# A decoder layer in one kernel: part of the 128x128 transposes of activations moved from TensorE to VectorE, and the weight pieces of the FFN moved to a later stage

## The chip, the cores and the metric

The kernel runs on one core of a Trainium2 chip. A core has TensorE (PE, matrix products, results in PSUM banks), VectorE (DVE), ScalarE (ACT), GpSimd (POOL) and SyncE (SP), which here only issues DMAs. The metric is the device time of one launch in microseconds (us), lower is better. Three runs of the kernel before took 669.89, 670.21 and 670.47 us; their median, 670.21 us, is the time before.

## The reference

One post-norm decoder layer in fp32 on x of 4 x 512 x 512 (batch, token, feature) with a context of 4 x 512 x 256:

```python
q, k, v = silu(x @ Wq), silu(x @ Wk), silu(x @ Wv)      # 16 heads of 32
o = lightning_attn(q, k, v, log_decay)                   # linear attention, chunks of 128 tokens, decay per head
gate = (x @ Wg1) @ Wg2
o = o * sigmoid(gate); o = o * rsqrt(mean(o*o per head) + 1e-5) * norm_w
x1 = layernorm(x + o @ Wo)
query, key = ctx @ Wq2.T + bq, ctx @ Wk2.T + bk          # 256 -> 128
x2 = layernorm(x1 + x1 @ softmax(query @ key.T).T)       # einsum('bln,bmn->blm', x1, attention)
h = silu((x2 @ fp8(gate_w)) * gate_scale) * ((x2 @ fp8(up_w)) * up_scale)   # 512 -> 1536
out = layernorm(x2 + (h @ fp8(down_w)) * down_scale)
```

## The kernel before, in words

Every fp32 operand of a large product is split into two parts, hi and lo, of a shorter type, and a product is three matmuls (hi by hi, lo by hi, hi by lo). ScalarE writes the hi part and VectorE subtracts it for the lo part. A product needs the features of an activation on the partitions, while DRAM holds the tokens outermost. So x, the context and x1 are loaded with 128 tokens on the partitions, and TensorE turns each 128x128 block by a matmul with the identity: x at L1291 (16 a batch), context and x1 at L703 (8 and 16 a batch). The results stand in PSUM, from where ScalarE (L1205, L603) and VectorE (L1465, L828) make hi and lo.

The five engines run the same list of stages, written out by hand, each engine its share of every stage; semaphores join them, and each engine works strictly in the order of the list. The parts are `first_batch_start` (weights, decay masks, x of batch 0), a hardware loop of three passes over `heads(i, i+1)` and `outputs_and_values(i, i+1)`, then `last_batch`, then the FFN.

- `heads(b, nb)`: four groups g of four heads. Per group: scores on TensorE (L1341), times the decay on VectorE (`probs`, L1480), the projections q and k of the next group (L1305), the sums with v and with the running state (`values`, L1270 and L1275, in four chunks c), the gate (TensorE L1368, ScalarE `gt` L1242), `gated` on VectorE (L1506, then a 32x32 block transpose L1510, squares on ScalarE, a sum L1515, L1517), `norm_factors` on GpSimd (L1141, L1143), and a group later `turned_back` (VectorE L1522) and `ot` (hi on ScalarE L1248, lo on VectorE L1526). In g=2 the x of the next batch is turned and split between the values.
- `outputs_and_values(b, nb)`: v of the next batch (L1316) with the low-rank gate product g1 (L1325) between its parts, then the output projection (L1385), the layernorm to x1, and the store of x1 to DRAM (L1024).
- `last_batch`: attention of batch 3, with the cross-attention of batch 0 (`X` stages) between its stages.
- FFN: per batch 12 tiles of gate and up products (L767), 4 tiles of down products (L781), and in 16 slots (`X_STAGES`) the cross-attention of the next batch (products L688, transposes L703).

`prep(b, r)`, r = 0 to 8 for each batch, prepares a piece of the FFN weights (rounding to fp8 values): a DMA issued by SyncE at L1020, two "magic" operations on VectorE (L1456, L1459), an addition (L1118) and a subtraction (L1124) on GpSimd. There are two buffers, so the load of piece r waits until GpSimd has finished piece r-2. SyncE also works through the list in order.

## Time and profile before

| | value |
|---|---|
| time, median of 3 runs | 670.21 us (669.89 to 670.47) |
| the profiled execution: time / span | 667.85 us / 666.1 us |
| PE busy | 628.8 us (94%) |
| DVE busy | 423.2 us (64%) |
| POOL busy | 339.2 us (51%) |
| ACT busy | 212.7 us (32%) |
| mean granted TensorE clock, 1 = 2.4 GHz | 0.989 |

The span is the time from the first to the last recorded instruction of the profiled execution. Busy time is summed for each engine; overlapping engines are each counted. A pass of the loop takes about 70 us (35 to 106, 106 to 176, 176 to 247 us of the trace), the last batch runs from 247 to about 330 us, and each of the periods of the FFN from there on takes 84.9 us.

### The profile page before, as it was taken

The page shows a single profiled execution, that of the slowest core. Times are in us where ns is not written, and L with a number is a line of the kernel's source. Part 1 is how long each engine was busy: PE and PEld are TensorE (multiplying, and loading weights), DVE is VectorE, ACT ScalarE, POOL GpSimd, SP SyncE. Part 2 cuts the span into 40 slices and gives each one's busy share as a digit, 9 for nine tenths or more (in the row PEclk, how much of TensorE's full clock was granted, in tenths as well). Part 3 has the DMA queues.
Part 4 walks back from the last instruction along what each step waited for, and adds up shares of the span by engine and source line. Part 5 has one row for each costly group of instructions (what it writes and reads, how often), then busy time and mean ns, then how long its engine had stood idle before and what let it go on. Part 6 is the DMA issues. An engine that isn't in the chain of part 4 may idle for free.

```text
span 666.1 us, 11933 instructions
## 1 busy us (share of the span) xinstructions
PE 628.8 (94%) x4508; PEld 401.6 (60%) x4508; DVE 423.2 (64%) x752; ACT 212.7 (32%) x426; POOL 339.2 (51%) x339
## 2 busy tenths in 40 slices
PE   3999999999999999867999999999999999999996
PEld 2876677666866686646855565455555555544444
DVE  3648857786678757788767755376545675535334
ACT  5433420343034312343624521145211452113310
POOL 1958765778466955766534232352233432326333
PEclk9999999999999999997989999999999999999999
DMA  6513312321204124410050011110110000001001
GB/s 205 142 50 96 90 39 94 95 94 47 94 25 164 31 72 104 143 65 16 22 185 1 0 33 32 47 47 0 31 32 31 31 0 0 0 16 48 0 1 63
DMA packets 29390, 38.18 MB, mean 57 GB/s; under 512 B 8880, under 2 KB 13232, under 8 KB 29360
## 3 DMA queue, kind: packets, MB, share of 16 engines
q1 hardware_dynamic: 27584, 37.25, 17.7%
q10 hardware_dynamic: 1776, 0.53, 0.3%
q8 instruction: 18, 0.29, 0.2%
q14 instruction: 12, 0.10, 0.1%
HBM read 29.39 MB, written 8.39 MB: 57 GB/s over the span
## 4 chain that ended last, share of the span: by engine, by line
PE 73%; DVE 16%; ACT 4%; issue 3%; DMA 1%; POOL 1%; DVEq 0%; ACTq 0%; POOLq 0%; SPq 0%
PE bank L767 22%; PE bank L781 12%; PE bank L688 9%; PE bank L1305 8%; PE bank L1385 6%; PE bank L1316 5%; PE bank L703 3%; DVE probs L1480 3%; DVE magic L1459 2%; DVE magic L1456 2%; PE bank L1341 1%; DVE ogt L1510 1%; PE bank L1270 1%; DVE og L1506 1%; PE bank L1325 1%
## 5 line engine op out<-in xcount | busy, mean ns | idle before, releaser
L767 PE MATMUL bank<-x2t_hi,wgu 128*128 128x512 f16 x384 | 146.7, 382 | 0.8 <-DVE fu L924 0.8
L767 PE MATMUL bank<-x2t_lo,wgu 128*128 128x512 f16 x384 | 146.6, 382 | 0.0
L582 POOL TENSOR_TENSOR fu_lo<-fu,fu_hi 128x512 f16<-128x512 f32 x48 | 55.8, 1163 | 135.1 <-ACT fu_hi L648 135.0
L781 PE MATMUL bank<-wdn,fu_hi 128*128 128x512 bf16 (+1 forms) x204 | 73.5, 367 | 0.0
L781 PE MATMUL bank<-wdn,fu_lo 128*128 128x512 bf16 (+1 forms) x204 | 73.5, 366 | 0.0
L654 ACT ACTIVATE th<-bank,tanh_scale 128x512 f32<-128x512 f32 x48 | 33.0, 688 | 120.4 <-PE bank L767 120.4
L1141 POOL TENSOR_TENSOR rs<-ss_e,neg_half 128x16 f32<-128x16 f32 x16 | 48.9, 3055 | 34.7 <-DVE ss_e L1517 34.7
L767 PEld LDWEIGHTS bank<-x2t_hi,wgu 128*128 128x128 f16 x384 | 37.7, 98 | 47.5 <-issue 4.6
L767 PEld LDWEIGHTS bank<-x2t_lo,wgu 128*128 128x128 f16 x384 | 37.8, 98 | 42.3 <-issue 1.1
L1118 POOL TENSOR_TENSOR raw<-raw,magic 128x512 f32<-128x512 f32 x36 | 50.4, 1401 | 17.7 <-DVE magic L1459 17.7
L919 DVE SCALAR_TENSOR_TENSOR tu<-th,bank 128x512 f32<-128x512 f32 x48 | 32.9, 686 | 35.6 <-ACT th L654 35.6
L924 DVE SCALAR_TENSOR_TENSOR fu<-bank,fuse_scale,tu 128x512 f32<-128x512 f32 x48 | 36.0, 751 | 15.3 <-PE bank L767 15.0
L1480 DVE TENSOR_TENSOR probs<-bank,decay 128x512 f32<-128x512 f32 x64 | 39.7, 682 | 4.0 <-PE bank L1341 4.0
L962 DVE TENSOR_TENSOR y<-bank,down_b 128x512 f32<-128x512 f32 x15 | 10.4, 692 | 45.1 <-PE bank L781 45.1
L551 POOL TENSOR_TENSOR ve<-mv,eps_tile 128x1 f32<-128x1 f32 x32 | 9.8, 308 | 56.8 <-DVE mv L941 40.9
L648 ACT ACTIVATE fu_hi<-fu 128x512 f16<-128x512 f32 x48 | 29.9, 622 | 13.2 <-DVE fu L924 13.2
L1124 POOL TENSOR_TENSOR wgu<-raw,magic 128x512 f32 (+1 forms) x24 | 31.1, 1297 | 3.8 <-POOL raw L1118 3.3
L781 PEld LDWEIGHTS bank<-wdn,fu_hi 128*128 128x128 f16 x204 | 20.0, 98 | 21.4 <-issue 0.8
L1305 PE MATMUL bank<-xt_hi,wq_hi 128*128 128x512 f32 x64 | 27.2, 425 | 5.6 <-DVE wq_lo L1398 5.6
L781 PEld LDWEIGHTS bank<-wdn,fu_lo 128*128 128x128 f16 x204 | 20.0, 98 | 20.6
L1526 DVE TENSOR_TENSOR ot_lo<-og,ot_hi 128x512 fp32r<-128x512 f32 x16 | 20.3, 1268 | 12.9 <-ACT ot_hi L1248 12.9
L590 POOL TENSOR_TENSOR y<-y,x2k 128x512 f32<-128x512 f32 x15 | 19.0, 1267 | 17.0 <-DVE y L962 17.0
(191 smaller groups left out, 1425.8 us busy)
## 6 DMA issues: line engine op xcount, KB each, us to landing
xy<-in_x_dram SPq DMA_DIRECT2D x32, 256.0 KB, 4.4
x_scratch<-xy SPq DMA_DIRECT2D x16, 256.0 KB, 2.2
x1n<-x_scratch SPq DMA_DIRECT2D x16, 256.0 KB, 2.9
out_dram<-y SPq DMA_DIRECT2D x16, 256.0 KB, 2.0
raw<-in_L_ffn_gate_w_dram SPq DMA_DIRECT2D x12, 256.0 KB, 2.8
raw<-in_L_ffn_up_w_dram SPq DMA_DIRECT2D x12, 256.0 KB, 2.8
raw<-in_L_ffn_down_w_dram SPq DMA_DIRECT2D x12, 256.0 KB, 2.7
cn<-in_ctx_dram SPq DMA_DIRECT2D x4, 512.0 KB, 4.0
```

The costliest lines, as they stand in the source:

```text
L582: nc.gpsimd.tensor_tensor(fu_lo[:, f, :], fu[:, f % 2, :], fu_hi[:, f, :], ALU.subtract).then_inc(flo_done, 1)
L654: nc.scalar.activation(th[:, f % 2, :], bank[f % 2][:], ACT.Tanh, scale=tanh_scale[:, f:f + 1]).then_inc(th_done, 1)
L688: mm = nc.tensor.matmul(out_, a(k), bb(k), start=(k == 0 and q == 0), stop=(k == len(ks) - 1 and q == 2))
L767: mm = nc.tensor.matmul(bank[first_bank + f % 2][:], wgu[:, w, k, f * P:(f + 1) * P], xt[:, k, :], start=(k + q == 0), stop=(k == K - 1 an ...
L781: mm = nc.tensor.matmul(bank[4 + t % 2 + h][:, cols], fa[:, f, t * P:(t + 1) * P], wdn[:, f, cols], start=(f + q == 0), stop=(f == FT - 1 ...
L924: nc.vector.scalar_tensor_tensor(out=fu[:, f % 2, :], in0=bank[2 + f % 2][:], scalar=fuse_scale[:, f:f + 1], in1=tu[:, f % 2, :], op0=ALU. ...
L1118: nc.gpsimd.tensor_tensor(piece, piece, magic[:, r % 2, :], ALU.add).then_inc(raw_added, 1)
L1141: nc.gpsimd.tensor_tensor(rs[:, g, :], ss_e[:, g, :], neg_half[:], ALU.pow).then_inc(rs_ready, 1)
L1305: mm = nc.tensor.matmul(bank[n % 2][:], wt["w" + name][:, k, g * P:(g + 1) * P], xt[:, k, :], start=(k + i == 0), stop=(k == K - 1 and i = ...
L1316: mm = nc.tensor.matmul(bank[n % 2][:], xt[:, k, t * P:(t + 1) * P], wt["wv"][:, k, :], start=(k + i == 0), stop=(k == K - 1 and i == 2))
L1385: mm = nc.tensor.matmul(bank[6 + c % 2][:], ot[:, k, c * P:(c + 1) * P], wt["wo"][:, k, :], start=(k + i == 0), stop=(k == K - 1 and i == 2))
L1480: nc.vector.tensor_tensor(probs[:, :, j, :], bank[SC_BANK[j]][:].rearrange("p (c s) -> p c s", c=C), decay[:, g, j, :].unsqueeze(1).to_bro ...
```

## The change

1. **Loads by blocks.** x of batches 1 to 3, the context and x1 of batches 1 to 3 are loaded so that each 32x32 block of features and tokens lands on the partitions that it needs: one DMA writes 32 partitions, 16 runs of 32 floats (128 bytes) in each, 64 KB. x takes 16 such DMAs a batch where it took 4, the context 8 where it took 1, x1 16 more (x1 is still loaded in the old form too, for the residual addition). VectorE then turns the 32x32 blocks in place, one operation for 128 partitions x 512: stages `x_turn` (4 a batch), `ctx_turn` (2) and `x1_turn` (4). TensorE has no transposes of them left, and hi and lo are made from SBUF. Batch 0 keeps the old way.
2. **Weight pieces.** In the loop g=2 has no `prep` left, g=3 ends with piece 4 in place of 6, and pieces 5, 6, 7, 8 are in the output stage, which had 7 and 8. The last batch is moved in the same way.
3. **Gate.** `gate` comes after `values` c=1, ahead of `ot`, where it came ahead of c=3. g1 comes after v tile 1 instead of after v tile 0.
4. **Start.** The DMA of `ldb` (log_decay) is the first on ScalarE's queue; `ldp` is copied from it by VectorE in place of four DMAs; four of the sixteen decay masks stand between the second and the third tile of x and twelve behind x, where eight stood ahead of it; VectorE makes hi and lo of wv.
5. **Cross-attention.** The context stage of the FFN's slots comes two slots later, x1 in slots 5 to 8. `load_ctx(1)` is issued inside the last batch, and so is `load_x1(1)`.

```diff
@@ views and loads of x
+    x_blocks = x.rearrange("b (r s) (k q e) -> b k q s r e", s=HD, q=J, e=HD)
+    ctx_blocks = ctx_in.rearrange("b (r s) (k q e) -> b q s k r e", s=HD, q=J, e=HD)
-                def load_x(b, t):
-                    sp.wait_ge(x1_stored[t], 16 * b)
-                    sp.dma_start(xy[:, t, :], x_t[b * C + t]).then_inc(x_loaded[t], 16)
+                def load_x_blocks(b):
+                    for t in range(C):
+                        sp.wait_ge(x1_stored[t], 16 * b)
+                    for k in range(K):
+                        for q in range(J):
+                            sp.dma_start(xyb[q * HD:(q + 1) * HD, k, :].rearrange("s (r e) -> s r e", e=HD),
+                                         x_blocks[b, k, q]).then_inc(x_blocks_loaded[k], 16)
@@ heads
-                    if g in (1, 3):
-                        st.append(("prep", b, (2, 5)[g // 2]))
+                    if g == 1:
+                        st.append(("prep", b, 2))
                     st.append(("k",) + later)
                     if g >= 1:
                         st.append(("turned_back", b, g - 1))
+                    if g == G - 2 and nb is not None:
+                        st += [("x_turn", nb, k) for k in range(2, K)]
                     for c in range(C):
                         if g == G - 2 and nb is not None:
                             st.append(("x", nb, c))
-                        if c == C - 1:
+                        st.append(("values", b, g, c))
+                        if c == 1:
                             st.append(("gate", b, g))
-                        st.append(("values", b, g, c))
                         if c == 1 and g >= 1:
                             st.append(("ot", b, g - 1))
-                    st += [("gated", b, g), ("k_turned",) + later, ("norm_factors", b, g), ("prep", b, (1, 3, 4, 6)[g])]
+                    st += [("gated", b, g), ("k_turned",) + later, ("norm_factors", b, g)]
+                    if g != 2:
+                        st.append(("prep", b, (1, 3, None, 4)[g]))
+                    if g == 1 and nb is not None:
+                        st += [("x_turn", nb, k) for k in range(2)]
@@ outputs_and_values
-                return [("v", nb, 0), ("g1", nb), ("v", nb, 1), ("prep", b, 7),
-                        ("v", nb, 2), ("turned_back", b, g), ("ot", b, g), ("v", nb, 3), ("out", b, 0), ("stats", b, 0), ("prep", b, 8),
+                return [("v", nb, 0), ("prep", b, 5), ("v", nb, 1), ("g1", nb), ("prep", b, 6),
+                        ("v", nb, 2), ("turned_back", b, g), ("ot", b, g), ("v", nb, 3), ("prep", b, 7),
+                        ("out", b, 0), ("stats", b, 0), ("prep", b, 8),
...
@@ the cross-attention's slots in the FFN
-            X_STAGES = [[("ctx",)], [], [("qk",)], [("en", 0, 1), ("soft", 0, 1)], [("x1t", 0, 1)],
-                        [("en", 2, 3), ("soft", 2, 3)], [("x1t", 2, 3)],
-                        [("at", 0, 1)], [("at", 2, 3)], [("xm", 0)], [("xm", 1)], [("xm", 2), ("xm", 3)],
-                        [("x2t", 0, 1)], [("x2t", 2, 3)], [], []]
+            X_STAGES = [[], [("ctx_turn",)], [("ctx",)], [("qk",)], [("en", 0, 1), ("soft", 0, 1)], [("x1_turn", 0)],
+                        [("en", 2, 3), ("soft", 2, 3), ("x1_turn", 1), ("x1t", 0)],
+                        [("at", 0, 1), ("x1_turn", 2), ("x1t", 1)],
+                        [("at", 2, 3), ("x1_turn", 3), ("x1t", 2), ("x1t", 3)], [("xm", 0)], [("xm", 1)],
+                        [("xm", 2), ("xm", 3)], [("x2t", 0, 1)], [("x2t", 2, 3)], [], []]
@@ VectorE
+                    elif name == "x_turn":
+                        k = a[0]
+                        dve.wait_ge(x_blocks_loaded[k], 16 * J * b)
+                        nc.vector.transpose(xyb[:, k, :], xyb[:, k, :]).then_inc(x_turned, 1)
                     elif name == "x":
                         t = a[0]
                         dve.wait_ge(xth_done, b * C + t + 1)
+                        if not isinstance(b, int):
+                            nc.vector.tensor_tensor(xt_lo[:, t, :], xyb[:, t, :], f32v(xt_hi[:, t, :]), ALU.subtract
+                                                    ).then_inc(xt_done, 1)
+                            return
@@ TensorE, q and k
                         for k in range(K):
+                            if name == "q" and g == 0 and not first_batch:
+                                pe.wait_ge(xt_done, xt_read(b, k))
...
@@ the start
-                return [("setup", 0, 0), ("masks", 0, 0), ("masks", 0, 1), ("x", 0, 0), ("x", 0, 1), ("x", 0, 2),
-                        ("x", 0, 3), ("setup", 0, 1), ("setup", 0, 2), ("masks", 0, 2), ("masks", 0, 3), ("setup", 0, 3),
+                return [("setup", 0, 0), ("setup", 0, 1), ("x", 0, 0), ("x", 0, 1), ("masks", 0, 0), ("setup", 0, 2),
+                        ("x", 0, 2), ("x", 0, 3), ("masks", 0, 1), ("masks", 0, 2), ("masks", 0, 3), ("setup", 0, 3),
...
```

On VectorE, around the change from g=1 to g=2 inside the loop, the list before has the sum of the squares, the two magic operations of piece 3 (`magic`) and then the products with the decay (`probs`):

```order
L1515 TENSOR_REDUCE ss_raw<-osq 128x16
L1517 TENSOR_SCALAR ss_e<-ss_raw 128x16
L1455 REGISTER_ALU
L1456 TENSOR_SCALAR magic<-raw 128x512
L1458 REGISTER_ALU
L1459 TENSOR_SCALAR magic<-magic 128x512
L1480 TENSOR_TENSOR probs<-bank,decay 128x4x128 x4
```

After the change:

```order
L1615 TENSOR_REDUCE ss_raw<-osq 128x16
L1617 TENSOR_SCALAR ss_e<-ss_raw 128x16
L1548 REGISTER_ALU
L1549 TENSOR_SCALAR magic<-raw 128x512
L1551 REGISTER_ALU
L1552 TENSOR_SCALAR magic<-magic 128x512
L1556 ISA
L1557 STREAM_TRANSPOSE xy<-xy 128x512 x2
L1580 TENSOR_TENSOR probs<-bank,decay 128x4x128 x4
```

The two turns of x (`xy<-xy`, with the wait ahead of them as an ISA row) have come between the magic operations and `probs`.

On VectorE in the output stage, before: the magic operations of piece 6, the split of g1 (`g_st`), those of piece 7, then `turned_back` (`og<-ogt`) and the split of the attention's last group (`ot_lo`):

```order
L1456 TENSOR_SCALAR magic<-raw 128x512
L1458 REGISTER_ALU
L1459 TENSOR_SCALAR magic<-magic 128x512
L1468 REGISTER_ALU
L1470 TENSOR_TENSOR g_st<-bank,g_st 32x512
L1455 REGISTER_ALU
L1456 TENSOR_SCALAR magic<-raw 128x512
L1458 REGISTER_ALU
L1459 TENSOR_SCALAR magic<-magic 128x512
L1522 STREAM_TRANSPOSE og<-ogt 128x512
L1526 TENSOR_TENSOR ot_lo<-og,ot_hi 128x512
```

After the change, from the magic operations of piece 5 on:

```order
L1548 REGISTER_ALU
L1549 TENSOR_SCALAR magic<-raw 128x512
L1551 REGISTER_ALU
L1552 TENSOR_SCALAR magic<-magic 128x512
L1569 REGISTER_ALU
L1571 TENSOR_TENSOR g_st<-bank,g_st 32x512
L1548 ISA
L1549 TENSOR_SCALAR magic<-raw 128x512
L1551 REGISTER_ALU
L1552 TENSOR_SCALAR magic<-magic 128x512
L1622 STREAM_TRANSPOSE og<-ogt 128x512
L1626 TENSOR_TENSOR ot_lo<-og,ot_hi 128x512
```

The split of g1 has a whole piece on either side as before, but the pieces are 5 and 6 instead of 6 and 7, and piece 4 is the one just ahead of these rows.

On ScalarE at the start, before: the DMAs of the first weights, `ldb`, `ldp`, then eight decay masks ahead of the hi parts of x (`xt_hi`):

```order
L1164 DMA wdn<-in_L_attn_Wq_dram 128x4x128
L1164 DMA wgu<-in_L_attn_Wk_dram 128x4x128
L1166 DMA ldb<-in_L_attn_log_decay_dram 128x16
L1169 DMA ldp<-in_L_attn_log_decay_dram 32x4x1 x4
L1195 ACT_TABLE_LOAD
L1195 ACTIVATE decay<-osq,ldb 128x128 x8
L1205 ACTIVATE xt_hi<-bank 128x4x128 x4
```

After the change:

```order
L1254 DMA ldb<-in_L_attn_log_decay_dram 128x16
L1257 DMA wdn<-in_L_attn_Wq_dram 128x4x128
L1257 DMA wgu<-in_L_attn_Wk_dram 128x4x128
L1294 ACT_TABLE_LOAD
L1294 ACTIVATE xt_hi<-bank 128x4x128 x2
L1279 ACTIVATE decay<-osq,ldb 128x128 x4
L1294 ACTIVATE xt_hi<-bank 128x4x128 x2
L1279 ACTIVATE decay<-osq,ldb 128x128 x12
```

`ldb` has moved to the front, the four DMAs of `ldp` are gone, and the hi parts of the first two tiles of x no longer stand behind a decay mask.

## Rows read from the trace of the kernel before

**Rows 1.** The page's part 4, the chain that ended last, share of the span by engine
```profile
PE 73%; DVE 16%; ACT 4%; issue 3%; DMA 1%; POOL 1%; DVEq 0%; ACTq 0%; POOLq 0%; SPq 0%
```

**Rows 2.** The waits of TensorE over the whole span: us in total, times, longest us
```profile
PE bank L1351 <- ACT gt L1242: 4.7, 11, 1.4
...
PE bank L1325 <- ACT kn L1236: 2.6, 3, 0.9
PE bank L703 <- DMA cn<-in_ctx_dram: 1.6, 1, 1.6
...
PE bank L688 <- DVE ct_lo L828: 1.4, 2, 0.7
```

**Rows 3.** The timeline of PE, one block of transposes (start us, us)
```profile
407.39 1.04 PE L703 MATMUL bank<-ident,x2n 128*128 128x128 f32 x8
408.26 0.38 PE L781 MATMUL bank<-wdn,fu_hi 128*128 128x512 bf16 x1
```

**Rows 4.** The chain of the first 30 us (start us, us, what)
```profile
1.87 5.34 DMA ldb<-in_L_attn_log_decay_dram
...
11.53 2.48 DVE xt_lo L1465 x4
```

**Rows 5.** The timeline of PE, the last transposes of x of batch 0
```profile
8.50 1.11 PE L1291 MATMUL bank<-ident,xy 128*128 128x128 f32 x4 [0.42 <-DMA xy<-in_x_dram]
```

**Rows 6.** The timeline of DVE, the split of a weight of the start
```profile
13.94 0.42 DVE L1396 CAST wq_hi<-wdn 128x512 fp32r<-128x512 f32 x1
14.39 0.69 DVE L1398 TENSOR_TENSOR wq_lo<-wdn,wq_hi 128x512 fp32r<-128x512 f32 x1
```

**Rows 7.** The timeline of DVE, second pass of the loop, group g=2
```profile
132.69 0.43 DVE L1459 TENSOR_SCALAR magic<-magic 128x512 f32<-128x512 f32 x1
133.04 2.48 DVE L1480 TENSOR_TENSOR probs<-bank,decay 128x512 f32<-128x512 f32 x4
...
142.10 0.71 DVE L1510 STREAM_TRANSPOSE ogt<-og 128x512 f32<-128x512 f32 x1
```

**Rows 8.** The chain there, the projection k ahead of the values
```profile
133.09 2.95 PE bank L1305 x12
```

**Rows 9.** The timeline of SyncE's queue, the issues of x
```profile
128.38 1.91 SPq L990 DMA_DIRECT2D xy<-in_x_dram  x4
```

**Rows 10.** The DMA view of one microsecond at the start, 19 to 20
```profile
DMA packets 1020, 0.24 MB, mean 238 GB/s; under 512 B 950, under 2 KB 967, under 8 KB 1020
```

**Rows 11.** The same view, 20 to 21
```profile
DMA packets 572, 0.13 MB, mean 129 GB/s; under 512 B 541, under 2 KB 541, under 8 KB 572
```

**Rows 12.** One line's DMAs of 64 KB with 128-byte runs, from issue to landing
```profile
DMA to landing us min/median/max: 2.6/3.8/9.9
```

**Rows 13.** The timeline of POOL, second pass, around the output stage
```profile
156.38 3.05 POOL L1141 TENSOR_TENSOR rs<-ss_e,neg_half 128x16 f32<-128x16 f32 x1 [0.70 <-DVE ss_e L1517]
159.51 1.05 POOL L1143 TENSOR_TENSOR ogt<-ogt,rs 128x512 f32<-128x512 f32 x1
160.52 1.47 POOL L1118 TENSOR_TENSOR raw<-raw,magic 128x512 f32<-128x512 f32 x1
162.19 1.29 POOL L1124 TENSOR_TENSOR wdn<-raw,magic 128x512 f32 x1 [0.20 <-POOL raw L1118]
```

**Rows 14.** The chain there, the output projections
```profile
166.66 10.88 PE bank L1385 x48
```

**Rows 15.** The page's part 6, the load of a weight piece
```profile
raw<-in_L_ffn_down_w_dram SPq DMA_DIRECT2D x12, 256.0 KB, 2.7
```

**Rows 16.** The timeline of DVE, the last of the attention's splits
```profile
165.13 1.63 DVE L1526 TENSOR_TENSOR ot_lo<-og,ot_hi 128x512 fp32r<-128x512 f32 x1 [2.23 <-ACT ot_hi L1248]
```

**Rows 17.** The timeline of DVE, batch 3
```profile
300.16 1.29 DVE L828 TENSOR_TENSOR x1t_lo<-bank,x1t_hi 128x512 fp32r<-128x512 f32 x2 [1.18 <-ACT x1t_hi L603]
```

**Rows 18.** Busy time of one period of the FFN: us, PE, PEld, DVE, ACT, POOL, clock
```profile
414.90:499.80 84.90, 84.21 (x410) 46.63 (x408) 47.82 (x83) 25.65 (x47) 29.61 (x36) 1.00 0.10 31
```

**Rows 19.** The same view of a stretch of batch 3 behind an idle TensorE
```profile
299.00:309.00 10.00, 6.29 (x26) 5.49 (x27) 7.76 (x16) 5.34 (x12) 7.78 (x5) 0.52 0.10 26
```

More of the change, by code:

```diff
@@ L430, in first_x, with xp_use @@
                 return isinstance(b, int) and b == 0
+            TURNS = [CT + k for k in range(KC)] + [x1t_use(t) for t in range(C)]
+            LATER = [n for n in range(XP_FIRST) if n not in TURNS]
+            def xp_use(b, n):
+                if first_x(b):
+                    return n
+                return XP_FIRST + XP_LATER * (b - 1) + LATER.index(n)
             def xp(b, n):
@@ L1044, in stage @@
                         if not isinstance(b, int):
-                            for t in range(C):
-                                load_x(b + 1, t)
+                            load_x_blocks(b + 1)
                         else:
@@ L1413, in set_up @@
                         nc.vector.tensor_copy(ramp_p[:], ramp_pi[:]).then_inc(ramps_done, 1)
+                        dve.wait_ge(ldb_loaded, 16)
+                        for j in range(J):
+                            r = slice(j * HD, (j + 1) * HD)
+                            nc.vector.tensor_copy(ldp[r, :], ldb[r, :].rearrange("p (g j) -> p g j", j=J)[:, :, j]
+                                                  ).then_inc(ldp_ready, 1)
                     elif part == 1:
```

220 lines of the change are left out of this document (141 added, 79 removed).

## The prediction

> **What bounds the kernel now.** I read the chain that ended last first: 73% of the span is TensorE's and 16% VectorE's [rows 1]. So time on TensorE counts wherever VectorE is not late, and stretches of the attention hang on VectorE. Next I read TensorE's waits [rows 2]: 4.7 us before the turn of k for ScalarE's `gt`, 2.6 us before g1 (three times 0.87, one in each pass of the loop), 1.6 us for the first context, 1.4 us for `ct_lo`. Then came the timelines of single places: the start, the groups g=1 to g=3 of the loop, the output stage, batch 3 and a period of the FFN. The working sums against the profiled execution's own 667.85 us; the median of the runs stands 2.36 us above it (670.21).
>
> **The transposes removed.** Between the start of a block of eight on TensorE and the start of the next matmul lie 408.26 - 407.39 = 0.87 us [rows 3], so 0.109 us each. x loses 3 x 16, the context 3 x 8, x1 3 x 16: 120 in all, 13.1 us of TensorE's own time. Of these 48 (5.25 us) lie in the loop and 72 (7.85 us) in the FFN.
>
> **Start.** TensorE's first projection begins at 15.2 us, though the last tile of x is turned at 8.50 + 1.11 = 9.6 us [rows 5]. What decides is a chain: the DMA of `ldb`, issued third, lands 1.87 + 5.34 = 7.2 us, decay masks follow on ScalarE, and then VectorE's four `xt_lo` run from 11.5 to 14.0 us [rows 4], with wq's hi and lo behind them [rows 6] to 15.1 us. Afterwards `ldb` goes first (about 1.1 us earlier, 6.2 us), VectorE copies `ldp`, then come wq (0.42 + 0.69), two `xt_lo` (1.24, half of the 2.48), wk (1.11) and two more (1.24): 6.2 + about 0.6 + 1.11 + 1.24 + 1.11 + 1.24 = 11.5, with steps of semaphores 11.7 us. That is 3.5 us sooner. Ends: 5.6 (the transposes' end) and 1.5 us gained. New on VectorE are four casts and four subtractions of wv, 4 x 1.11 = 4.4 us, done at 16.1, while v begins after q and k, some 7 us after 11.7; only the arrival of wv's DMA is open, 0.3 us (0 to 1.5). **Net -3.2.**
>
> **Loop, each of three passes.** Gains: 16 x 0.109 = 1.75; the `gt` wait, since the gate moves ahead of `ot` on ScalarE, about 1.3 (4.7 us over the four batches); the wait ahead of g1, 0.87, since a tile of v more stands before it. Together 3.9.
>
> Losses, first place: the products of g=2. VectorE began `probs` at 133.04 and took 2.48 us [rows 7]; TensorE reached the values after its projection k at 133.09 + 2.95 = 136.04 [rows 8], so VectorE is only 0.5 us ahead. Now two turns stand ahead of `probs`. One costs 0.71 us by the same operation on the same tile size [rows 7]. But the second has to wait for its blocks. SyncE issued four x DMAs from 128.38 in 1.91 us [rows 9], 0.48 each; the eighth of the new ones leaves at 132.2. A line at the start loads 64 KB in runs of 128 bytes too, and takes 2.6 us at least, 3.8 in the median [rows 12]: 134.8 to 136.0, I take 135.1. Turn until 135.8, `probs` until 138.3: TensorE waits 2.3 us. The ends: 1.2 us gained back if blocks land at once (133.1 + 1.4 + 2.5 = 137.0), and 9.9 us for a landing [rows 12] at the other.
>
> Second place: turns 2 and 3 follow; the last block is issued at 128.38 + 16 x 0.48 = 136.1, lands about 139.3, turned by 140.0. The splits of x now read SBUF only. `og` of g=2 comes some 2 to 3 us later, and piece 4's magic operations (0.86, 2 x 0.43 [rows 7]) no longer stand between it and `probs` of g=3. I take 1.2 us of wait in g=3 (0 to 3).
>
> Third place: the output stage. VectorE's list now has piece 6 ahead of `turned_back`, and piece 6 uses the buffer of piece 4, which GpSimd finishes only after the norm factors: 156.38 + 3.05 + 1.05 + 1.47 + 1.29 [rows 13] and 0.3 of gaps = 163.5; its load takes 2.7 [rows 15], 166.2; magic 0.86, turn 0.71, ScalarE's copy of the same size taken at 0.7, and `ot_lo`, which was 1.63 beside GpSimd's work [rows 16], here 1.0 to 1.6: 169.5 to 170.1, with semaphores 170.2. TensorE started the output product at 166.66 and does 48 matmuls in 10.88 [rows 14], 0.227 each. It needs the last group from its tenth matmul on, at 166.66 + 9 x 0.227 = 168.7, and without the wait ahead of g1 0.87 sooner, 167.8. A wait of 2.4 us, of which I take 2.2 (0 to 4).
>
> Sum of a pass: -3.9 + 2.3 + 1.2 + 2.2 = +1.8. **Three passes: +5.4** (-9, with B's full case and better, to +23, rival C's).
>
> **Last batch.** VectorE decides there. Out of its way are piece 4's two magic operations (0.86) and the gap of 1.18 before `x1t_lo`, now a stage later [rows 17]. Moving loads of the context and x1 here costs SyncE's queue, which is otherwise idle. **-2.0** (0 to -4).
>
> **FFN.** A period has 84.21 us of TensorE in 84.90, VectorE 47.82 [rows 18]. Ten turns and splits from SBUF add about 6 x 0.71 = 4.3 us there (the splits themselves were there before), which an engine with 37 us to spare hides, save for bursts in slots 6 to 8 that can delay a `fu`, which I take at 0.5 in all, 0.2 a period. Gains: 7.85, the context wait 1.6 (its DMA is issued in batch 3 and used two slots later) and `ct_lo` 1.4 [rows 2]. **-10.3** (-11 to -6).
>
> **Sum:** -3.2 + 5.4 - 2.0 - 10.3 = -10.1; 667.85 - 10.1 = 657.75, and + 2.36 for the median = **660.1 us**.
>
> **A rule against the change.** At the start one microsecond moved 1020 packets, 950 of them under 512 bytes [rows 10], the next 572, of them 541 short [rows 11]. A block DMA is 512 packets of 128 bytes: 512 / 1020 = 0.50 us by the first row, 512 / 541 = 0.95 by the second. The Trainium skill, page "DMA: Bandwidth & Descriptors", section "Specifications", says that a transfer wants at least 512 bytes for line rate and is read, modified and written below that. At 238 GB/s against 129 in those two rows the trace agrees in the second row more than in the first; by the rule the time would be rival C's, by the first row the forecast's.
>
> **Rivals.**
> A, the forecast as above: 655 to 665, chance 0.5.
> B, the loop is not delayed: `probs` of g=2 waits little, since blocks land in 2.6 us or sooner, and piece 6 comes in time because VectorE reaches it late anyway. For it: the whole of the 3.9 us gain is real TensorE time. Against it: the three places have margins of 0.5 us at most. With half of the losses gone (2.9 us a pass) the time is 660.1 - 8.6 = 651.5, with a third gone (1.9) it is 654.4. I put B at 654, chance 0.2.
> C, the blocks are slow: at 0.95 us each [rows 11] the eighth lands near 128.4 + 7.6 + 2.9 = 138.9 and the sixteenth near 146.5. VectorE stands in the turns, which are in the list ahead of `probs` and `og`, and leaves the fourth at 147.2 instead of 140.0, 7.2 us later; 1.2 of it I count as slack ahead of g=3, so a pass takes 6.0 us more: 660.1 + 18.0 = 678. Break-even with the kernel before needs 10.1 / 3 = 3.4 us a pass, that is (3.4 + 1.2) / 16 = 0.29 us more for each DMA: the rival decides from 0.79 us on. For it: 16 x 512 packets where 4 x 128 were; against it: in the loop few other loads run beside, where the start had all weights in flight. Chance 0.14.
> D, TensorE's clock: after an idle stretch of TensorE in batch 3 its granted clock stood at 0.52, the 1.2 GHz level, for 10 us [rows 19]. In that stretch TensorE was busy for 6.29 us, half of which the full clock would have saved, 3.1. If the new waits of 2 us and more bring that on once in each pass: 660.1 + 9.4 = 669.5, no change. Chance 0.14.
> That the transposes stay on TensorE is excluded by the order of its instructions; the remaining 0.02 is for it and the like.
>
> **How the numbers follow.** A measurement tells 0.2%, 1.3 us, from no change. Faster: A 0.5, B 0.2, 0.08 of D (some passes only) and the 0.02, so 0.80; same: the rest of D, 0.06; slower: C, 0.14. The range that holds 8 in 10 leaves out C and the far half of B: 652.5 to 671.
>
> **What would show it.** TensorE's first projection near 11.7 us. In the loop no rows of transposes on TensorE; waits for `probs` ahead of values of g=2 of about 2 us and for `ot_lo` ahead of the output products of about 2; passes of 70.2 + 1.8 = 72.0 us. The context's wait of 1.6 us gone, FFN periods of 84.9 - 24 x 0.109 + 0.2 = 82.5 us. Block DMAs of 0.5 us each and 2.6 to 3.8 to landing. It is wrong if the passes get shorter than 70 us (B), if a block DMA takes 0.8 us or more (C), or if the clock in the loop shows 0.5 (D).

## The result and the profile after

The changed kernel takes 662.31 us, the median of four runs (660.64 to 662.96), against 670.20 us (669.89 to 670.47): the ratio is 0.9879, interval 0.9860 to 0.9897, so 7.9 us faster, against 10.1 us forecast. Its profiled execution took 662.28 us with a span of 660.2, 5.9 us less than the span before; the rest of the 7.9 is that the profiled execution before, 667.85 us, was a short one of its kind. Run again beside other kernels (E5), the changed kernel was 7.0 us faster than the kernel before.

What its page says in the lines that answer to those of before (the chain's shares by engine, and the block loads of x with the median to landing):

```profile
span 660.2 us, 11902 instructions
...
PE 620.5 (94%) x4388; PEld 390.1 (59%) x4388; DVE 436.1 (66%) x792; ACT 210.5 (32%) x422; POOL 329.5 (50%) x337
...
PE 56%; DVE 16%; POOL 13%; ACT 5%; issue 4%; DMA 3%; SPq 2%; DVEq 0%; POOLq 0%; ACTq 0%
...
xy<-in_x_dram SPq DMA_DIRECT2D x48, 64.0 KB, 2.4
```

TensorE has 120 instructions less and 8.3 us less of busy time. The chain that ended last was 73% TensorE [rows 1]; now GpSimd holds 13% of it, SyncE 2% and DMA 3%. TensorE's waits changed places (total, times, longest):

```profile
PE bank L1359 <- DVE probs L1580: 7.0, 7, 2.0
...
PE bank L1471 <- DVE ot_lo L1626: 3.4, 3, 1.2
PE bank L755 <- DVE ct_lo L952: 2.9, 2, 1.5
PE bank L840 <- DVE fu L1016: 2.7, 4, 0.8
```

The waits for `gt`, for `kn` ahead of g1, and for the first context [rows 2] are gone. In their place stand 7.0 us before the values, 3.4 before the output products, 2.9 for `ct_lo` (the lo part of the context) and 2.7 for `fu` (the product of gate and up that VectorE finishes for each tile of the FFN).

By stages, from the start of TensorE's first matmul of each (the passes from scores of g=0 to scores of g=0):

| | before | after | difference | forecast |
|---|---|---|---|---|
| first projection q starts | 15.22 | 11.97 | -3.25 | -3.5 |
| first scores start | 38.64 | 36.20 | -2.44 | -3.2 |
| pass 1, 2, 3 | 71.31, 70.24, 70.28 | 72.38, 73.04, 71.16 | +1.07, +2.80, +0.88 = +4.75 | +5.4 |
| last batch, to the FFN's first tile | 85.54 | 82.91 | -2.6 | -2.0 |
| FFN periods | 88.67, 86.11, 86.12, 63.1 | 83.92, 85.69, 85.69, 63.1 | -4.75, -0.42, -0.43, 0 = -5.6 | -10.3 |

**The start.** TensorE begins q at 11.97; the chain there is now (start us, us):

```profile
1.26 5.94 DMA wdn<-in_L_attn_Wq_dram
...
7.22 0.44 DVE wq_hi L1482
...
8.38 1.20 DVE xt_lo L1566 x2
...
10.72 1.21 DVE xt_lo L1566 x2
...
11.97 8.52 PE bank L1391 x24
20.49 5.45 PE bank L1402 x24
```

The log_decay is out of the chain. The DMA of wq, landing at 7.2, has taken its place, about where `ldb` had landed before [rows 4]; the gain comes from what no longer stands between it and the splits of x. Of the 3.25 us gained at q, 0.8 are gone at the first scores. The first q and k products (L1391, L1305 before) take 8.52 us, where before they took 7.71:

```profile
15.22 7.71 PE bank L1305 x24
22.93 5.45 PE bank L1316 x24
```

After the change TensorE's matmuls of 512 columns follow one another by 0.43 us until 17.7 us and by 0.23 us from there on; before, by 0.43 us until 19.2 us. The half pace lasts longer after the change (5.7 us against 4.0), though the view of windows gives the granted clock as 1.00 for both. It varies from execution to execution: over the profiled kernels of this study 6.9 to 8.4 us lie between the first q and the first v, and the kernels with the new start have their first scores at 34.8 to 36.2 us.

**The loop.** VectorE in pass 2, around g=2 (start us, us; the square brackets say how long the engine stood still ahead of it, and for what):

```profile
131.85 0.43 DVE L1552 TENSOR_SCALAR magic<-magic 128x512 f32<-128x512 f32 x1
132.19 0.70 DVE L1557 STREAM_TRANSPOSE xy<-xy 128x512 f32<-128x512 f32 x1
133.71 0.71 DVE L1557 STREAM_TRANSPOSE xy<-xy 128x512 f32<-128x512 f32 x1 [0.81 <-DMA xy<-in_x_dram]
134.35 2.44 DVE L1580 TENSOR_TENSOR probs<-bank,decay 128x512 f32<-128x512 f32 x4
```

The magic operation is 0.84 us earlier than before [rows 7] and `probs` 1.3 us later. Between them lie two turns of 0.70 and 0.71, and 0.81 us in which VectorE stands still for the second tile's blocks. TensorE, with no transposes to fill that time, waits 1.94 us:

```profile
136.85 0.42 PE L1359 MATMUL bank<-probs,v 128*32 128x128 f32 x8 [1.94 <-DVE probs L1580]
...
169.80 0.50 PE L1471 MATMUL bank<-wo_hi,ot_hi 128*128 128x512 f32 x1 [1.08 <-DVE ot_lo L1626]
```

Then comes what the trace of waits doesn't say. The view by windows has the clock in the third column from the right:

```profile
133.00:137.00 4.00, 2.06 (x16) 1.39 (x15) 3.25 (x7) 1.63 (x3) 3.87 (x3) 1.00 0.74 116
137.00:144.00 7.00, 6.76 (x84) 3.42 (x81) 6.69 (x12) 2.22 (x5) 2.24 (x2) 0.52 0.59 181
144.00:150.00 6.00, 6.00 (x61) 4.69 (x55) 4.24 (x10) 2.08 (x6) 4.35 (x3) 0.99 0.16 60
...
210.00:217.00 7.00, 6.76 (x102) 4.39 (x103) 6.61 (x13) 2.40 (x5) 2.24 (x2) 1.00 0.65 187
```

After the wait TensorE's clock stood at 0.52 for 7 us, the level of 1.2 GHz, and 84 matmuls were done in 6.76 us of busy time. In pass 3 the same place had the same wait (2.02 us), no fall, and 102 matmuls in the same 6.76 us. Pass 1 fell (0.66 over 64 to 74 us), pass 2 fell, pass 3 did not: 72.4, 73.0 and 71.2 us. Pass 3 has a second wait instead, in g=3, for `kn`, which ScalarE writes behind the squares of g=2:

```profile
218.36 0.40 PE L1447 MATMUL bank<-v,kn 128*32 128x32 f32 x24 [0.57 <-ACT kn L1325]
```

**The output stage.** The last group's turn and split on VectorE in pass 2:

```profile
166.85 0.43 DVE L1549 TENSOR_SCALAR magic<-raw 128x512 uint32<-128x512 uint32 x1 [4.26 <-DMA raw<-in_L_ffn_down_w_dram]
167.31 0.43 DVE L1552 TENSOR_SCALAR magic<-magic 128x512 f32<-128x512 f32 x1
167.65 0.70 DVE L1622 STREAM_TRANSPOSE og<-ogt 128x512 f32<-128x512 f32 x1
169.05 0.69 DVE L1626 TENSOR_TENSOR ot_lo<-og,ot_hi 128x512 fp32r<-128x512 f32 x1 [0.70 <-ACT ot_hi L1337]
```

VectorE waits 4.26 us for piece 6's load before it turns the last group, and `ot_lo` ends at 169.74. `ot_lo` itself took 0.69, not the 1.63 of [rows 16]. GpSimd stood still from 169.11 to 169.30 as it began, where in [rows 16] it was at work; that this is the reason was not tested.

**The FFN.** A middle period (from the first tile of one batch to the first tile of the next), first before, then after:

```profile
424.68:510.79 86.11, 85.42 (x417) 47.52 (x416) 48.98 (x84) 26.47 (x48) 29.61 (x36) 1.00 0.10 31
```

```profile
419.61:505.30 85.69, 83.22 (x393) 44.61 (x392) 53.37 (x90) 26.53 (x48) 30.11 (x36) 1.00 0.19 43
```

The 24 matmuls are gone, TensorE's busy time fell by 2.20 us, and the period by 0.42. TensorE's idle time rose from 0.69 to 2.47 us. Where it went is a stretch of 8 us on VectorE, behind the layernorm of the batch before (L1025):

```profile
428.24 1.25 DVE L1025 TENSOR_SCALAR y<-y,mv,rstd 128x512 f32<-128x512 f32 x1 [2.87 <-POOL rstd L612]
429.41 0.68 DVE L1011 SCALAR_TENSOR_TENSOR tu<-th,bank 128x512 f32<-128x512 f32 x1
430.12 0.75 DVE L1016 SCALAR_TENSOR_TENSOR fu<-bank,fuse_scale,tu 128x512 f32<-128x512 f32 x1
430.79 1.29 DVE L944 STREAM_TRANSPOSE cn<-cn 128x512 f32<-128x512 f32 x2
432.01 0.65 DVE L1011 SCALAR_TENSOR_TENSOR tu<-th,bank 128x512 f32<-128x512 f32 x1
432.69 0.75 DVE L1016 SCALAR_TENSOR_TENSOR fu<-bank,fuse_scale,tu 128x512 f32<-128x512 f32 x1
433.36 2.52 DVE L952 TENSOR_TENSOR ct_lo<-cn,ct_hi 128x512 fp32r<-128x512 f32 x2
```

```profile
430.93 0.39 PE L840 MATMUL bank<-x2t_hi,wgu 128*128 128x512 f16 x1 [0.80 <-DVE fu L1016]
...
436.01 0.50 PE L755 MATMUL bank<-ct_hi,xw_hi 128*128 128x512 f32 x1 [1.46 <-DVE ct_lo L952]
```

VectorE waits 2.87 us for `rstd` (the layernorm's factor, from GpSimd), works through these seven rows without a gap, and TensorE waits for the third and the last: 0.80 + 1.46. The remaining 0.21 us of waits is for the splits of x1. Before, TensorE turned the context in the first slot and waited only once, 0.69. The two splits of the context take 2.52 us here; the same two took 1.28 in the first period. Beside these GpSimd was at work for 2.1 of the 2.52 us; in the first period it had ended at 348.42, just ahead of the splits:

```profile
348.49 1.28 DVE L952 TENSOR_TENSOR ct_lo<-cn,ct_hi 128x512 fp32r<-128x512 f32 x2
```

```profile
432.73 1.04 POOL L637 TENSOR_TENSOR x2k<-x2n,one 128x512 f32<-128x512 f32 x1
434.18 1.15 POOL L640 TENSOR_TENSOR fu_lo<-fu,fu_hi 128x512 f16<-128x512 f32 x1 [0.41 <-ACT fu_hi L715]
435.30 1.49 POOL L637 TENSOR_TENSOR x2k<-x2n,one 128x512 f32<-128x512 f32 x1
```

So 1.24 of the 1.46 us for `ct_lo` are the slower splits. That GpSimd's work makes them slower fits, but was not tested by itself.

### The profile page after: what moved, and what is told of

Read it like the earlier page. It is cut to its first block, busy times and chain, and to the rows that moved or that the text cites. A ratio compares the mean times of both kernels' runs of the same rounds, so it can differ in the third digit from the quotient of the medians.

```text
span 660.2 us, 11902 instructions
## 1 busy us (share of the span) xinstructions
PE 620.5 (94%) x4388; PEld 390.1 (59%) x4388; DVE 436.1 (66%) x792; ACT 210.5 (32%) x422; POOL 329.5 (50%) x337
## 4 chain that ended last, share of the span: by engine, by line
PE 56%; DVE 16%; POOL 13%; ACT 5%; issue 4%; DMA 3%; SPq 2%; DVEq 0%; POOLq 0%; ACTq 0%
PE bank L840 20%; PE bank L854 13%; PE bank L755 8%; PE bank L1391 6%; POOL raw L1209 3%; POOL rs L1232 3%; DVE probs L1580 3%; PE bank L1359 2%; PE bank L1402 2%; POOL wdn L1215 2%; PE bank L1364 2%; POOL wgu L1215 1%; SPq L1085 1%; PE bank L770 1%; DMA raw<-in_L_ffn_down_w_dram 1%
## 5 line engine op out<-in xcount | busy, mean ns | idle before, releaser
L1209 POOL TENSOR_TENSOR raw<-raw,magic 128x512 f32<-128x512 f32 x36 | 48.7, 1352 | 26.1 <-DVE magic L1552 26.1
L1359 PE MATMUL bank<-probs,v 128*32 128x128 f32 x512 | 26.3, 291 | 8.7 <-DVE probs L1580 7.0
L1549 DVE TENSOR_SCALAR magic<-raw 128x512 uint32<-128x512 uint32 x36 | 22.4, 622 | 14.0 <-DMA raw<-in_L_ffn_down_w_dram 14.0
L1391 PE MATMUL bank<-xt_hi,wq_hi 128*128 128x512 f32 x64 | 28.0, 437 | 1.6 <-DVE xt_lo L1566 1.6
```

The lines of the kernel that those rows point to most:

```text
L1209: nc.gpsimd.tensor_tensor(piece, piece, magic[:, r % 2, :], ALU.add).then_inc(raw_added, 1)
L1359: mm = nc.tensor.matmul(bank[4][j * HD:(j + 1) * HD, span], v[:, c, cols], probs[:, c, j, :], start=(c == 0), stop=(c == 0), skip_group_ch ...
L1391: mm = nc.tensor.matmul(bank[n % 2][:], wt["w" + name][:, k, g * P:(g + 1) * P], xt[:, k, :], start=(k + i == 0), stop=(k == K - 1 and i = ...
```

## The experiments

The theories: W, the two turns ahead of `probs` and the late blocks make TensorE wait, and the clock falls behind the wait. O, piece 6 makes `ot_lo` late. F, in the FFN the context's turns and splits stand behind the layernorm. Against each stands that VectorE's total work decides and a wait only changes its place. All kernels in a group of four (three in the last) shared runs of the kernel before on one chip; its median was 667.83, 669.73 and 668.33 us. The ratios are to that. The changed kernel itself ran in the second group only (E5, 0.9901) and in the measurement above (0.9879), so what E1 to E4 gain over it is compared across two chips, and the passes and periods of the traces are the surer measure.

**E1. The first two turns behind the products.**

```diff
-                    if g == 1 and nb is not None:
-                        st += [("x_turn", nb, k) for k in range(2)]
...
-                        st += [("x_turn", nb, k) for k in range(2, K)]
+                        st += [("x_turn", nb, k) for k in range(K)]
```

> The changed kernel with the first two turns of x moved from ahead of the products with the decay of g=2 to behind them (all four stand together ahead of the values). Theory W (the turn waits for its blocks and holds VectorE, so TensorE waits 1.9 to 2.0 us for the products in each pass, and that wait lets the clock fall to half in two of three passes, 2.1 to 2.4 us each): the wait for the products of g=2 falls to about 0, the granted clock stays at 1.00 in all passes, and the time falls by up to 3 x 1.95 + 2 x 2.2 = 10 us, less what the two turns (1.3 us) then cost ahead of the gated product of g=2: 5 to 8 us faster. Rival V (VectorE's total work decides there, wherever the turns stand): the wait moves to g=3 in the same size, within 1.5 us of the changed kernel.

662.22 us (657.38 to 664.48), ratio 0.9911 (0.9888 to 0.9935); the changed kernel had 0.9901 (E5), so it is the same. The wait for `probs` of g=2 went, and two others came a little later:

```profile
135.71 0.55 PE L1435 MATMUL bank<-ident,kf 128*128 128x128 f32 x3 [0.91 <-ACT gt L1329]
...
142.12 0.40 PE L1445 MATMUL bank<-v,kn 128*32 128x32 f32 x24 [1.79 <-ACT kn L1323]
```

In its profiled execution no pass saw a fall of the clock, and the passes took 70.6, 71.3 and 71.2 us, the last two as pass 3 of the changed kernel. So rival V holds: the four turns (2.8 us of VectorE, with the waits for blocks) lengthen VectorE's chain wherever they stand. Theory W is wrong in its first half: without the wait for `probs` the passes are no shorter than the changed kernel's pass 3. The spread of 7 us goes with the clock: the profiled execution is the fastest, 657.38 us at a mean clock of 0.993, and the other five had 0.984 to 0.991 and took 660.3 to 664.5. So moving the wait did not keep the clock up in every execution.

**E2. Dead work in the wait.**

```diff
+                    elif name == "fill":
+                        pe.wait_ge(qkv_done, qkv_read(b, pa_use("q", G - 1)))
+                        for k in range(4 * K):
+                            nc.tensor.transpose(bank[pa_use("q", G - 1) % 2][:, (k % K) * P:(k % K + 1) * P], ident[:], ident[:])
```

> The changed kernel with 16 dead 128x128 transposes of the identity on TensorE ahead of the values of g=2 in each pass of the loop, in place of the 16 that the change took out; no result of theirs is read. It adds 1.75 us of TensorE work a pass where TensorE waited 1.94 us. Theory C (the fall of the clock behind that wait costs 2.1 to 2.4 us in two passes of three): the wait shrinks to about 0.2, the granted clock stays at 1.00, and the kernel with more work is 3 to 5 us faster. Rival N (the clock's fall costs nothing on the end or comes from something else): the same time within 0.7 us, or up to 1 us slower.

658.67 us (657.57 to 659.79), ratio 0.9856 (0.9835 to 0.9878): 3.0 us faster than the changed kernel's 0.9901, 1.5 us faster than its 0.9879, with 48 transposes more to do. Four of its five executions had a mean clock of 0.994; the changed kernel's ten had 0.978 to 0.986. Around g=2 the clock stood at full in every pass of the profiled one:

```profile
63.00:73.00 10.00, 7.87 (x107) 4.66 (x104) 7.92 (x17) 4.11 (x11) 2.79 (x3) 1.00 0.70 185
136.00:146.00 10.00, 9.08 (x127) 6.21 (x128) 9.23 (x16) 4.20 (x10) 4.03 (x3) 1.00 0.52 156
207.00:217.00 10.00, 9.11 (x131) 6.13 (x128) 9.23 (x17) 4.20 (x10) 4.03 (x3) 1.00 0.48 160
```

The passes took 71.5, 71.1 and 71.2 us, 2.8 us less in all than those of the changed kernel's trace above. Theory C holds, at the low end of its 3 to 5 us: the falls cost about 3 us, and passes 2 and 3 without them are 71.1 to 71.2 whether TensorE waits or works there.

**E3. Piece 6 behind v tile 3.**

```diff
-                return [("v", nb, 0), ("prep", b, 5), ("v", nb, 1), ("g1", nb), ("prep", b, 6),
-                        ("v", nb, 2), ("turned_back", b, g), ("ot", b, g), ("v", nb, 3), ("prep", b, 7),
+                return [("v", nb, 0), ("prep", b, 5), ("v", nb, 1), ("g1", nb),
+                        ("v", nb, 2), ("turned_back", b, g), ("ot", b, g), ("v", nb, 3), ("prep", b, 6), ("prep", b, 7),
```

> The changed kernel with weight piece 6 moved in the loop's output stage from ahead of the turn back of the last group to behind v tile 3, next to piece 7. Theory O (VectorE waits 4.3 us for the load of piece 6, and the splits behind it make TensorE wait 1.1 us before the tenth output matmul): the wait for ot_lo vanishes, 3 x 1.1 = 3.3 us faster, 2.5 to 3.5. Rival P (the pieces come back later: piece 8 and the next batch's piece 0 then hold the layernorm or the next group): 0 to 1.5 us faster or up to 2 us slower, with a new wait behind the output stage.

661.81 us (660.44 to 663.17), ratio 0.9903 (0.9881 to 0.9925): no gain clear of the noise. The wait for `ot_lo` vanished, and 0.20 and 0.47 us for the residual addition came in the output products of each pass. Theory O fails and rival P's 0 to 1.5 us holds. The traces leave room for a small gain: every pass of this execution saw the clock fall, pass 2 only shortly (0.73 over 135 to 140 us), and they took 72.2, 71.4 and 72.9 us, where the changed kernel's with a full fall took 72.4, 72.6 and 73.0.

**E4. The context ahead of the layernorm tail.**

```diff
-            X_STAGES = [[], [("ctx_turn",)], [("ctx",)], [("qk",)], ...
+            X_STAGES = [[("ctx_turn",)], [("ctx",)], [], [("qk",)], ...
...
+                        if f == 0 and i + 1 < B:
+                            x_stage(i + 1, ("ctx_turn",))
                         if f == 0 and i > 0:
                             tail(i - 1)
```

> The changed kernel with the turns of the context moved ahead of the layernorm tail of the batch before in the FFN's first slot, and the context's hi and lo parts one slot earlier. Theory F (in the second and third period of the FFN TensorE waits 1.46 us for ct_lo because VectorE's turns and splits stand behind that tail): both waits go, 2 x 1.46 = 2.9 us faster, while the wait of 0.80 us for fu stays. Rival G (VectorE's total work up to there decides): the wait for fu grows by what the ct_lo wait loses, since the splits now stand ahead of a fu: the same within 1 us.

658.01 us (657.07 to 662.33), ratio 0.9856 (0.9828 to 0.9884). The two middle periods took 84.10 and 84.13 us in place of 85.69: 1.6 us each, without a wait for `ct_lo`; the wait for `fu` grew from 0.80 to 0.94. Theory F holds. But the splits of the context, which here stand where GpSimd is idle for most of them, also took 1.28 us in place of 2.52, so the run does not separate their place behind the layernorm from their own length. The second period of this kernel, to be read beside the one above:

```profile
422.66:506.76 84.10, 82.95 (x393) 44.67 (x392) 52.22 (x90) 26.38 (x48) 30.13 (x36) 1.00 0.20 44
```

**E5. The changed kernel again.**

> The changed kernel itself, beside the three kernels of this group on one chip. Every theory: 659 to 662 us here, by how many of the passes and of batch 3 see the clock at 0.5 for 7 us (each such fall costs 2 to 2.5 us); passes without it take 71.2 us from scores to scores, with it 72.4 to 73.0.

662.70 us (660.64 to 664.65), ratio 0.9901 (0.9876 to 0.9927), just above the 659 to 662 expected. In the profiled execution only pass 1 fell: 72.6, then 71.1 and 71.1 us; passes 2 and 3 waited for `kn` in g=3, 0.87 and 0.64 us. Against the same passes without a fall, here and in E2, a fall costs 0.9 to 2.0 us, less than was expected.

**E6. x loaded and turned as before.**

```diff
-                            load_x_blocks(b + 1)
+                            for t in range(C):
+                                load_x(b + 1, t)
...
-                    if name == "x" and first_batch:
+                    if name == "x":
...
+                            mm = nc.tensor.transpose(bank[x_bank(b, t)][:, k * P:(k + 1) * P],
+                                                     xy[:, t, k * P:(k + 1) * P], ident[:])
```

> The changed kernel with x of the batches 1 to 3 loaded and turned as before (4 DMAs, 16 transposes on TensorE), all else as changed. Theory X (the blocks of x cost the loop more than they save: 1.75 us of TensorE saved a pass against a wait of 1.94 us, and the clock that falls behind it): no wait for the products of g=2 and no fall of the clock in the loop, passes of 69.5 to 70.5 us, 3 to 6 us faster than the changed kernel. Rival Y (without the blocks TensorE's transposes come back in full, 3 x 1.75 = 5.2 us, since the chain of VectorE was no worse): 0 to 4 us slower than the changed kernel, passes of 72 us and more.

656.47 us (654.71 to 657.32), ratio 0.9807 (0.9781 to 0.9834), 6.2 us faster than the changed kernel on the same chip. Passes of 69.5, 70.2 and 70.2 us, no fall of the clock in the loop, no wait at g=2. Theory X. Against E2's passes without a fall (71.5, 71.1, 71.2) that is 2.0 + 0.9 + 1.0 = 3.9 us; the remaining 2.3 us of the 6.2 is about what the falls cost, by E2.

**E7. E6 with E4's context.**

> As the kernel with x turned by TensorE, and with the turns of the context moved ahead of the layernorm tail in the FFN's first slot and its hi and lo parts one slot earlier. By the theory that the two places are independent: 2 x 1.6 = 3.2 us faster than the kernel with x turned by TensorE alone, FFN periods of 84.1 us in place of 85.7, and by both theories together about 655 us. Rival (the time in the FFN's first slots comes back where the loop no longer ends with a delay): less than 1.5 us.

653.24 us (651.90 to 654.46), ratio 0.9758 (0.9732 to 0.9784), 3.2 us faster than E6, periods of 84.1 us: the two places are independent.

**E8. The weight pieces where they stood.**

```diff
-                    if g != 2:
-                        st.append(("prep", b, (1, 3, None, 4)[g]))
+                    st.append(("prep", b, (1, 3, 4, 6)[g]))
...
-                return [("v", nb, 0), ("prep", b, 5), ("v", nb, 1), ("g1", nb), ("prep", b, 6),
+                return [("v", nb, 0), ("v", nb, 1), ("g1", nb), ("prep", b, 7),
```

> The changed kernel with the nine weight pieces where they stood before (in the loop pieces 4 to 6 in g=2 and g=3, in the last batch likewise). Theory M (the move pays: it takes 0.9 us of VectorE's work out of the chain of g=2 and g=3 and costs 1.1 us of wait for ot_lo in the output stage): passes 0 to 1 us longer, the last batch 0.9 us longer, 1 to 4 us slower than the changed kernel, without the wait for ot_lo. Rival L (the wait for ot_lo and the load behind GpSimd cost more than the move brings): 1 to 3 us faster.

657.89 us (654.03 to 659.33), ratio 0.9818 (0.9789 to 0.9847), 4.8 us faster than the changed kernel on the same chip. Rival L, and more than it said. The last batch took 83.5 us in place of 82.9. In its profiled execution all three passes saw the clock fall and took 71.1, 71.3 and 70.8 us, where the changed kernel's passes with a fall take 72.4 to 73.0.

**E9. E7 with the weight pieces where they stood** (the edits of E4, E6 and E8 together). What stays of the change is the start, the gate and g1, and context and x1 by blocks.

> The kernel of the last group with x turned by TensorE and the context earlier, and with the weight pieces where they stood before. What is left of the change is the start, the gate and g1 moved, and the context and x1 by blocks. Theory S (the waits for ot_lo, 1.0 to 1.4 us a pass, come from the moved pieces and nothing hides them): passes of 69.0 us where they were 70.1, the last batch 0.5 to 1 us longer, 2 to 3.5 us faster than the same kernel with the pieces moved, about 650.5 us. Rival T (the pieces in g=2 and g=3 delay VectorE again, as the move was meant to avoid): a wait for gt or probs of about 1 us a pass comes in their place, within 1 us of it.

647.78 us (645.18 to 648.00), ratio 0.9667 (0.9633 to 0.9701): the best kernel of this study, 20.5 us under the kernel before by the medians. Passes of 68.12, 68.11 and 68.10 us against 69.7, 70.1 and 70.3 in E7, 1.6 to 2.2 us each, and 0.65 us less in the last batch: 5.5 us faster than E7 by the medians of two groups, 6.1 by the ratios, where theory S expected 2 to 3.5 and rival T nothing. In the loop there was no wait of TensorE of 0.2 us or more. Its longest waits lie elsewhere:

```profile
PE bank L1378 <- DMA xy<-in_x_dram: 6.2, 4, 5.2
PE bank L840 <- DVE fu L1016: 2.7, 3, 0.9
PE bank L770 <- DVE x1t_lo L901: 2.3, 1, 2.3
PE bank L770 <- DVE att L979: 2.1, 1, 2.1
```

In pass 3 the scores of g=1 begin 7.63 us after those of g=0, in E7 8.28, which is 0.65 of that pass's 2.18 us; another 1.24 us are the wait for `ot_lo`. So the move costs in two places: in the output stage, and in the next pass's g=0, where VectorE comes later from the layernorm, with the pieces done beside the output ahead of it. In pass 1, which has no output stage ahead of it, the first distance is 7.6 us in every kernel.

**E10. The gate and g1 alone, on the kernel before.**

```diff
-                        if c == C - 1:
-                            st.append(("gate", b, g))
                         st.append(("values", b, g, c))
+                        if c == 1:
+                            st.append(("gate", b, g))
...
-                return [("v", nb, 0), ("g1", nb), ("v", nb, 1), ("prep", b, 7),
+                return [("v", nb, 0), ("v", nb, 1), ("g1", nb), ("prep", b, 7),
```

> The kernel before with nothing but the gate moved to behind values c=1 and g1 to behind v tile 1. Theory: the waits for gt (1.44 in the first pass, 0.4 in the others) and ahead of g1 (0.87 each) go, passes of 69.0 us where they were 70.25, 3 x 0.87 + 2.2 = 4.8 us faster than the kernel before. Rival (VectorE's chain decides behind them, so that another wait comes): under 2 us faster.

662.41 us (661.93 to 662.73), ratio 0.9898 (0.9865 to 0.9930), 5.9 us faster than the kernel before in its group, a little more than the 4.8 expected: these few lines alone bring most of what the whole change brings (7.0 us in E5, 7.9 in the first measurement). Passes of 69.25, 68.24 and 68.22 us, 2.0 us less each. One wait came new, in pass 1:

```profile
62.84 0.40 PE L1361 MATMUL bank<-v,kn 128*32 128x32 f32 x24 [1.00 <-ACT kn L1236]
```

**E11. x by blocks with the dead transposes, pieces where they stood, the context earlier** (the edits of E2, E4 and E8 together).

> The changed kernel (x by blocks) with the 16 dead transposes in g=2, the context earlier and the weight pieces where they stood before. It has the TensorE work of the kernel with x turned by TensorE and the VectorE work of x by blocks. Theory Z (the two turns ahead of the products of g=2 still delay VectorE's chain, so x by blocks loses even where TensorE's work and clock are the same): passes of 69.5 to 70.5 us, 1.5 to 4 us slower than the kernel with x turned by TensorE. Rival (all of the loss of x by blocks was the clock): the same within 1 us.

651.38 us (650.42 to 653.39), ratio 0.9743 (0.9708 to 0.9777), 3.6 us slower than E9 with the same number of matmuls (4436) and without a fall in the loop. Passes of 70.3, 69.3 and 69.3 us, 2.2, 1.2 and 1.2 us over E9's 68.1. Theory Z: x by blocks, its turns and the waits for its blocks, costs 1.2 to 2.2 us a pass even where the clock and TensorE's work are equal. TensorE waits for `kn`, which hangs on VectorE's chain (three times, up to 1.3 us):

```profile
PE bank L1449 <- ACT kn L1327: 2.5, 3, 1.3
```

## Why the prediction came out as it did, step by step

The time and the sign were right: 660.1 forecast, 662.3 measured, inside the range. The steps were not all right, and part of the closeness is luck. By the spans of the two profiled executions the change brought 5.9 us where the sum had 10.1. The forecast of the time is only 2.2 us off because it added 2.36 us for the distance between the profiled execution before and the median; the changed kernel's profiled execution, 662.28 us, has no such distance to its median.

- **The start** was right at the first projection: -3.25 us (-3.5). Of it 0.8 us was lost before the loop, where the sum allowed 0.3 for the arrival of wv. That term was nothing: wv's DMA landed at 14.8 us, but v began at 20.3 without a wait. The 0.8 us went in the q and k products, whose half pace lasted longer; the prediction had no term for that.
- **The gate and g1** were right in cause and size: 2.2 us a pass forecast, 2.0 measured alone (E10).
- **The loop's first loss** showed up as described: a wait of 2.3 us forecast, 1.94 measured, with 0.81 us of VectorE's standing for the second tile's blocks. But it is not a cost of that place: E1 took the two turns away from there and the passes stayed at 71.2 to 71.3 us. What costs is the length of VectorE's chain, 1.2 to 2.2 us a pass by E11. The landing was 2.4 us, under the 2.6 to 3.8 of [rows 12].
- **The wait in g=3** (1.2 us, 0 to 3) came as a wait for `kn` of 0.57 to 0.87 us in the changed kernel's passes without a fall, and not at all in those with one.
- **The wait for `ot_lo`**: 2.2 us forecast, 1.06 to 1.25 measured. The load came as worked out (VectorE has piece 6 at 166.85, forecast 166.2), but the split took 0.69 where 1.0 to 1.6 was taken. The move cost another 0.65 us in the next pass's g=0 (E9), which the prediction did not have: together about 1.9 a pass, near the sum's 2.2.
- **Rival D**, the clock, was given 0.14 as an alternative to the forecast. It happened, in two of three passes in the profile, beside the other losses and not in place of them, and the prediction had named a clock of 0.5 in the loop as a sign that it is wrong. Its price was 3.1 us a pass in the text; measured 0.9 to 2.0. The loop's sum of +4.75 us is near +5.4 only because the falls (3 us) stood in for the overestimated waits: E2's passes without a fall are 2.0 us over those of the kernel before, where the sum without a fall had 5.4.
- **Rival C**, slow blocks, did not happen. SyncE issued the sixteen in 8.4 us, 0.53 each:

```profile
127.65 8.41 SPq L1085 DMA_DIRECT2D xy<-in_x_dram  x16
```

  The issue sets the rhythm. Of the 6.1 us from the first issue to the second turn (133.71), 3.7 are the seven issues ahead of the last one that it needs, and 2.4 the landing. What set the 0.53 us is the issue, which [rows 9] had at 0.48; that the packets of [rows 10] give 0.50 is a coincidence of size, and the 0.95 of [rows 11] did not come. The Trainium skill, page "DMA: Bandwidth & Descriptors", section "Specifications", asks for 512 bytes for line rate; in the loop the rate was not what bound, so these runs neither confirm nor refute it.
- **The last batch** was right in size: -2.6 against -2.0. The wait for `x1t_lo` fell from 3.64 to 2.33 us, 1.3 where 1.18 was forecast. The pieces were worth 0.5 and not 0.86: with them back, E8's last batch is 83.46 us against 82.91. A part may be the clock, which over 298 to 310 us was granted at 0.57 before and 0.72 after.
- **The FFN failed**: -10.3 forecast, -5.6 measured. The step at fault is the sentence that an engine with 37 us to spare hides the turns. The spare time is a mean over the period. TensorE's saving lies in the first slots, and there VectorE is behind the layernorm of the batch before, and its splits of the context are twice as long. The `ct_lo` wait, booked as 1.4 us gained, became 2.9 us. In each middle period the prediction had 2.62 + 0.69 - 0.2 = 3.1 us gained, and 0.42 came: 1.46 us of wait for `ct_lo` where none was forecast, 0.80 for `fu`, 0.21 for the splits of x1, about the 0.2 allowed for bursts, and TensorE's busy time fell by 2.20 us and not by 2.62. The first period, where no layernorm stands ahead, gave 4.75 us, with the context's wait gone. About 1.2 us of it is luck of the clock: the execution before had a short fall there (0.72 over 336 to 342 us), the one after had none, and in E5, with such a fall, the changed kernel's first period is 85.13 us and not 83.92. E4 moved the turns past the tail and had 3.2 us back. The prediction also read the length of a period as 84.9 us from a window that was not one; from first tile to first tile it is 86.1.

So of the change's parts, by kernels that do it alone or undo it: the gate and g1 bring 5.9 us (E10), x by blocks costs 6.2 us (E6), the weight pieces 4.8 (E8). No kernel separates the others; read from the stages of the traces, the start brings about 2.4, the new order of the last batch some 2 of its 2.6, and context and x1 by blocks with the earlier loads 4.4 to 5.6 in the FFN. The parts do not add up exactly, as the clock's falls depend on the waits that all of them make.

## What to carry to other kernels

A wait taken off the critical engine is a gain only if the engine that takes over the work has time at that place; look at the few microseconds before each hand-over, not at the busy share of the stretch. When several edits go in together, run the small ones alone: here the reordering of two stages was worth most of the whole gain, and two of the large parts, meant to save time, cost it. And before an idle gap on TensorE is accepted as "only 2 us", look at the granted clock behind it.

## What the runs showed of the hardware that was not expected

- A wait of TensorE of about 2 us in the loop was followed by the half clock in some passes and not in others of the same execution: after waits of 1.71 and 1.94 us it fell, after 2.02 us it did not. In the five profiled executions with this wait (the changed kernel, E3, E4, E5, E8: 15 waits of 1.62 to 2.21 us) the clock fell behind 12. In E1's, with waits of 0.9 us in g=2 and 1.8 to 1.9 in g=3, it fell behind none. Filling the wait with dead transposes kept the clock at full in every pass of the profiled execution and made the kernel about 3 us faster with more work (E2).
- Block DMAs of 64 KB with runs of 128 bytes landed 2.0 to 2.8 us after issue, against 2.7 us for a weight piece of 256 KB; their price is the 0.53 us of SyncE's queue that each takes.
- The same split of two 128x512 tiles from SBUF took 1.28 us in one period of the FFN and 2.52 in the next two. GpSimd was at work beside those of 2.52 us and idle beside those of 1.28; in E4, where it was idle for most of them, all three took 1.28. That this is the reason fits, and was not tested by itself.
